# Seeding the score banks in PSUM from ScalarE instead of adding the squares on GpSimd (graph layer with nearest neighbours, one Trainium2 core)

## The chip, the cores and the metric

The kernel is one program on one core of a Trainium2 chip. The metric is the device time of one execution in microseconds. Engines are called by their names or as the profile writes them: PE (TensorE), DVE (VectorE), ACT (ScalarE), POOL (GpSimd), SP (SyncE, which here only issues transfers).

## The reference

N = 8192 rows, 128 features, a sparse adjacency A stored dense (8192 x 8192 float32, 268 MB). Cut to what matters:

```
lap_mul(A, x) = d * (A @ (d * x)),  d = 1/sqrt(row sums of A)
z   = leaky_relu(lap_mul(A, x) @ W1 + b1)
d2  = |z_i|^2 + |z_j|^2 - 2 z_i.z_j            (8192 x 8192)
S   = exp(-sqrt(d2 + 1e-10) / 2), kept only for the 4 largest of each row
out = lap_mul(S + A, x) @ W2 + b2
y   = layernorm(x + out)
```

For row i the four largest S are the four largest scores z_i.z_j - 0.5*|z_j|^2. The kernel never forms S: it computes the score rows, takes the largest eight with their places from each quarter of a row, and then the largest of those.

## The kernel before

The work runs in four stages, one after the other. Pass 1 and pass 2 (to about 1155 us) read A twice, form its row sums and the first product, and leave z transposed in SBUF as two float32r parts `zTh` and `zTl` (8192 columns each), and `sqb`, which holds -0.5*|z_j|^2 for every column j, the same on all 128 partitions.

The score stage (about 1155 to 2665 us) handles 64 tiles of 128 rows, in 8 groups (`GT` = 8). A tile has four quarters of 2048 columns (`NQ`), a quarter has two halves of 1024 (`HW`, `NH` = 8 to a tile). A half lives in two of the four PSUM banks `gb`: even halves in banks 0 and 1, odd halves in banks 2 and 3. Per half PE does six 128x512 matmuls (`score_quarter`, L765 to L767), ACT copies the two banks to the score row in SBUF (`scores`, L556; the row is called `keys`, but it lies in the buffer `y1`, which the profile writes as y), and frees the banks (`gram_free` after an even half, `quarter_ready` after an odd one). When a quarter is there, POOL adds `sqb` to it in place (`add_squares`, L426) and signals `quarter_keyed`; DVE then takes MAX8 of it (`largest`, L1001) and FIND_INDEX8 (`places`, L1006), and signals `quarter_free`, for which ACT waits before it writes the same quarter of the next tile: there is one score row of four quarters.

After a group, DVE turns the top values into squared distances (`distances`, L1040 to L1045) and, spread over the quarters of the next group's tiles, places into row numbers (`place_to_row`, L974 to L989, 14 steps). ACT does square root and exponential (`exp_group`, L575 and L580, each with a table load) after the second tile of the next group, POOL the new degrees (`row_weights`) after its third tile, `scaled_rows` (L453) after the sixth, and the transfer of a table of scaled rows to HBM (`store_table`, L431) after the eighth.

From tile 20 on (`LAG` = 20) PE also does the second A product: after each quarter's scores one block of A (four fp32 matmuls, two instructions each, L783), which DVE adds to `aggT` (L1031). Tiles 0 to 19 have no product. Below, "the first 20 tiles" and "the last 44 tiles" are these two parts.

The tail (from about 2656 us) does the 20 products that are left, gathers the four neighbour rows of each row with 256 indirect transfers issued by POOL (L493), sums them on DVE (L1083, L1085), multiplies by W2 and normalises.

All order is written out by hand: each engine has one program in order, and waits on counting semaphores. Nothing is planned at run time. An instruction behind a waiting one on the same engine waits too.

Of the kernel before, what the change touches and what calls it, by code (L numbers as in the profile page):

```python
# [28 lines left out]
ALU = mybir.AluOpType  # L29
# [17 lines left out]
def gnn_resnorm(nc, x, xT, adjb, W1, b1, W2, b2, out):  # L47
# [73 lines left out]
    with whole:  # L121
# [4 lines left out]
        def sem(name):  # L126
            return whole.enter_context(nc.semaphore(name))
# [59 lines left out]
        sqb_ready = sem("sqb_ready")  # L187
        sqb_done = sem("sqb_done")
        stat_ready = sem("stat_ready")
        gram_free = sem("gram_free")  # L190
        gram_ready = sem("gram_ready")
        quarter_ready = sem("quarter_ready")
        quarter_keyed = sem("quarter_keyed")
        quarter_free = sem("quarter_free")
        knn_step = sem("knn_step")
        top_ready = sem("top_ready")
# [195 lines left out]
        def _(pool):  # L392
# [26 lines left out]
            pool.memset(aggT[:], 0.0).then_inc(agg_zeroed, 1)  # L419


            def add_squares(t):

                for q in range(NQ):
                    pool.wait_ge(quarter_ready, t * NQ + q + 2)
                    pool.tensor_tensor(keys[:, q, :], keys[:, q, :], sqb[:, q * QW:(q + 1) * QW], ALU.add  # L426
                                       ).then_inc(quarter_keyed, 1)

            def store_table(g):
                pool.wait_ge(yw_done, g + 2)  # L430
                pool.dma_start(yw_t[:, ds(g * GT, GT), :], xw_g[:].rearrange("p (t f) -> p t f", f=D)  # L431
                               ).then_inc(yw_stored, 16)
# [17 lines left out]
            def scaled_rows(g):  # L450

                pool.wait_ge(xg_loaded, 16 * (g + 1))
                pool.tensor_tensor(ystage[:], ystage[:], d2_g[:].unsqueeze(2).to_broadcast([P, GT, D]),  # L453
                                   ALU.mult).then_inc(ystage_ready, 1)

            def group(g, first=False):

                with pool.Fori(0, 3) as k:
                    add_squares(g * GT + k)
                if not first:  # L460
                    row_weights(g - 1)
                with pool.Fori(3, 6) as k:
                    add_squares(g * GT + k)
                if not first:
                    scaled_rows(g - 1)
                add_squares(g * GT + 6)
                add_squares(g * GT + 7)
                if not first:
                    store_table(g - 1)

            pool.wait_ge(sqb_done, NB)
            group(0, first=True)
            with pool.Fori(1, NG) as g:
                group(g)
            row_weights(NG - 1)
            store_table(NG - 1)

# [20 lines left out]
        @block.scalar  # L498
        def _(act):

            for count in (gram_free, quarter_ready, ycur_ready):
                act.sem_inc(count, 1)
            for count in y_stored:
                act.sem_inc(count, 16)
            act.wait_ge(consts_loaded, 4 * 16)
# [39 lines left out]
            def stationary(t, par):  # L545
                for dst, src in ((stat_h, zTh), (stat_l, zTl)):
                    ins = act.activation(dst[:, par, :], src[:, ds(t * P, P)].bitcast(F32), ACT.Copy)
                ins.then_inc(stat_ready, 1)

            def scores(t, par, last=False):  # L550
                for h in range(NH):
                    act.wait_ge(gram_ready, t * NH + h + 1)
                    q = h // 2
                    if h % 2 == 0:
                        act.wait_ge(quarter_free, t * NQ + q + 1)
                    ins = act.activation(keys[:, q, (h % 2) * HW:(h % 2 + 1) * HW],  # L556
                                         gb[:, 2 * (h % 2):2 * (h % 2) + 2, :].rearrange("p a b -> p (a b)"),
                                         ACT.Copy)
                    ins.then_inc(gram_free, 1) if h % 2 == 0 else ins.then_inc(quarter_ready, 1)
                    if h == 0 and not last:  # L560

                        stationary(t + 1, 1 - par)
# [45 lines left out]
            act.wait_ge(p2_rows, LONE)  # L608
            load_x(0)
            stationary(0, 0)  # L610
            group(0, False, first=True)
            group(1, False)
            with act.Fori(2, NG - 1) as g:
# [15 lines left out]
            def norm_load(q, par):  # L629
                act.dma_start(xb[:, par], x_t[:, ds(q * GT, GT), :]).then_inc(xb_loaded[par], 16)  # L630

            act.wait_ge(quarter_keyed, NQ * NT)
            act.wait_ge(pool_consts, CONSTS + 1)

            def finish(q, par, more):
# [20 lines left out]
        def _(pe):  # L656
# [95 lines left out]
            pe.sem_inc(prod_ready, IBS)  # L752
            pe.sem_inc(block_used, IBS)

            def score_quarter(t, par, q):

                for h in range(2 * q, 2 * q + 2):
                    if h % 2 == 0:
                        pe.wait_ge(gram_free, t * NQ + q + 1)
                    else:  # L760
                        pe.wait_ge(quarter_ready, t * NQ + q + 1)
                    for c in range(2):
                        bank = gb[:, 2 * (h % 2) + c, :]
                        cols = slice((2 * h + c) * BLK, (2 * h + c + 1) * BLK)
                        pe.matmul(bank, stat_h[:, par, :], zTh[:, cols], start=True, stop=False)  # L765
                        pe.matmul(bank, stat_h[:, par, :], zTl[:, cols], start=False, stop=False)  # L766
                        mm = pe.matmul(bank, stat_l[:, par, :], zTh[:, cols], start=False, stop=True)  # L767
                    mm.then_inc(gram_ready, 1)

            def a_block(s, par, i, tail=False, last=False):  # L770
# [57 lines left out]
                group(g, g - 1, g)  # L828


            pe.wait_ge(quarter_ready, NQ * NT + 1)
            pe.wait_ge(gram_free, NQ * NT + 1)
            x_w2(NG - 1, gb[:, 2:4, :], xt_last)

            def tail_step(s, par, last=False):
# [38 lines left out]
        def _(dve):  # L874
# [118 lines left out]
            def neighbours(g, k, table, first):  # L993

                at = (g * GT + k) * (NQ + 1)
                all8 = cand[:, k % 2, :]

                def largest(q):
                    dve.wait_ge(quarter_keyed, (g * GT + k) * NQ + q + 1)
                    apart(dve)  # L1000
                    dve.max(cand[:, k % 2, q * TOP:(q + 1) * TOP], keys[:, q, :]).then_inc(knn_step, 1)  # L1001

                def places(q):
                    dve.wait_ge(knn_step, at + q + 1)
# [193 lines left out]
```

## Time and profile before

| what | us |
|---|---|
| device time, median of 3 runs | 3045.73 (3041.25 to 3045.87) |
| span of the profiled execution | 3047.7 |
| PE, DVE, POOL, ACT busy in it | 2660.3, 2225.1, 1521.1, 644.2 |
| POOL's additions L426, 256 of them | 1171.4 (4586 ns each) |
| ACT's copies L556, 512 of them | 519.3 (1024 ns each) |
| MAX8 L1001 and FIND_INDEX8 L1006, 256 each | 583.5 and 584.5 |

The page gives no other time of the profiled execution than its span; the span is 2.0 us above the median of the runs. A busy share says how much of the whole span an engine worked; as the stages have different limits, each stage has to be read by itself. Starts of matmuls are recorded, their ends are modelled, so that the pitch from one start to the next is the number to trust.

### The profile page before, as it was taken

What the parts mean: (1) busy time and instruction counts of PE and PEld (TensorE: products, weight loads), DVE (VectorE), ACT (ScalarE), POOL (GpSimd) and SP (SyncE); (2) the same over time, 40 slices, a digit from 0 to 9 for tenths busy, and PEclk for the clock granted to TensorE, in tenths of its full rate; (3) what the DMA queues carried; (4) which work ended last, traced back from release to release, by engine and by line L of the source; (5) the groups of instructions that cost most, each with busy time, mean ns of one, the idle gap of its engine ahead of it and who ended that gap; (6) DMA issues with size and microseconds to landing.
All of it is one profiled execution on the core that took longest, in us unless ns stands there. A gap on an engine that the chain in (4) does not pass through costs nothing. (4 is left out here: it accounts for less than half of the span.)

```text
span 3047.7 us, 25287 instructions
## 1 busy us (share of the span) xinstructions
PE 2660.3 (87%) x7776; PEld 1470.3 (48%) x7776; DVE 2225.1 (73%) x2360; ACT 644.2 (21%) x874; POOL 1521.1 (50%) x629
## 2 busy tenths in 40 slices
PE   0377899999999997767689999999999999998794
PEld 0133344444444445545456666666666666543342
DVE  5888876756331127999998988989989889822376
ACT  0000000000010004444333333333333333300000
POOL 0000000000000008989887777777777777667775
PEclk9788999999999998988899999999999999998897
DMA  9999978776477751000024444444444444598794
GB/s 371 395 395 405 371 311 338 315 291 268 179 252 280 282 205 49 0 7 1 14 78 174 181 174 172 179 165 182 184 175 183 172 179 172 200 355 292 262 338 137
DMA packets 123137, 661.86 MB, mean 217 GB/s; under 512 B 14256, under 2 KB 39344, under 8 KB 47536
## 3 DMA queue, kind: packets, MB, share of 16 engines
q1 hardware_dynamic: 87456, 623.09, 52.5%
q0 software_dynamic: 9344, 20.99, 2.2%
q10 hardware_dynamic: 26256, 16.84, 1.9%
q8 instruction: 34, 0.56, 0.1%
q14 instruction: 47, 0.39, 0.0%
HBM read 652.48 MB, written 8.39 MB: 217 GB/s over the span
## 5 line engine op out<-in xcount | busy, mean ns | idle before, releaser
L426 POOL TENSOR_TENSOR y<-y,sqb 128x2048 f32<-128x2048 f32 x256 | 1171.4, 4586 | 293.4 <-ACT y L556 292.4
L556 ACT ACTIVATE y<-gb 128x1024 f32<-128x1024 f32 x512 | 519.3, 1024 | 918.6 <-PE gb L767 688.8
L1001 DVE MAX8 cand<-y 128x8 f32<-128x2048 f32 x256 | 583.5, 2279 | 90.4 <-POOL y L426 79.2
L783 PE MATMUL pp<-a_ring,ycur 128*128 128x512 f32 x1408 | 632.5, 592 | 0.0
L765 PE MATMUL gb<-zTh,stat_h 128*128 128x512 f32 x1024 | 491.3, 480 | 125.0 <-ACT y L556 123.4
L1006 DVE FIND_INDEX8 cand_at<-cand,y 128x8 uint32<-128x2048 f32 x256 | 584.5, 2283 | 1.5 <-issue 1.5
L889 DVE TENSOR_TENSOR acc<-acc,ring 128x2048 f32<-128x2048 f32 x202 | 463.0, 2292 | 156.3 <-DMA ring<-adjb 154.4
L415 POOL TENSOR_TENSOR d_c<-rs_c,neghalf 128x4 f32<-128x4 f32 x16 | 45.5, 2842 | 769.8 <-ACT rs_c L509 769.8
L766 PE MATMUL gb<-zTl,stat_h 128*128 128x512 f32 x1024 | 415.3, 406 | 0.0
L767 PE MATMUL gb<-zTh,stat_l 128*128 128x512 f32 x1024 | 414.3, 405 | 0.0
L783 PEld LDWEIGHTS pp<-a_ring,ycur 128*128 128x128 f32 x1408 | 265.8, 189 | 267.2 <-issue 253.7
L683 PE MATMUL pp<-ring,y 128*128 128x512 f32 x720 | 332.3, 618 | 41.4 <-ACT d_all L515 22.5
L783 PE MATMUL pp<-a_tail,ycur 128*128 128x512 f32 x640 | 290.1, 614 | 32.2 <-DVE aggT L1031 18.0
L765 PEld LDWEIGHTS gb<-zTh,stat_h 128*128 128x128 f32 x1024 | 200.8, 196 | 236.1 <-ACT y L556 141.0
L683 PE MATMUL gb<-ring,y 128*128 128x512 f32 x592 | 272.7, 615 | 30.4 <-ACT d_all L515 19.6
L493 POOL DMA_INDIRECT rows<-yw_table,idx_c x256 | 249.0, 973 | 93.7 <-issue 80.4
L723 PE MATMUL pp<-ring,y 128*128 128x512 f32 x624 | 274.7, 592 | 0.0
L683 PEld LDWEIGHTS pp<-ring,y 128*128 128x128 f32 x720 | 142.1, 199 | 220.9 <-issue 200.4
L766 PEld LDWEIGHTS gb<-zTl,stat_h 128*128 128x128 f32 x1024 | 201.7, 197 | 74.4 <-issue 40.4
L767 PEld LDWEIGHTS gb<-zTh,stat_l 128*128 128x128 f32 x1024 | 201.2, 197 | 45.1
L783 PEld LDWEIGHTS pp<-a_tail,ycur 128*128 128x128 f32 x640 | 125.8, 199 | 191.2 <-issue 190.6
L683 PEld LDWEIGHTS gb<-ring,y 128*128 128x128 f32 x592 | 116.2, 198 | 176.9 <-issue 164.3
(106 smaller groups left out, 1247.1 us busy)
## 6 DMA issues: line engine op xcount, KB each, us to landing
ring<-adjb SPq DMA_DIRECT2D x308, 1024.0 KB, 9.5
a_ring<-adjb SPq DMA_DIRECT2D x176, 1024.0 KB, 6.5
a_tail<-adjb SPq DMA_DIRECT2D x80, 1024.0 KB, 6.8
aggT<-adjb SPq DMA_DIRECT2D x26, 1024.0 KB, 12.5
ystage<-x ACTq DMA_DIRECT2D x8, 512.0 KB, 8.8
yw_table<-xw_g POOLq DMA_DIRECT2D x8, 512.0 KB, 7.7
rows<-yw_table,idx_c POOLq DMA_INDIRECT x256
xb<-x ACTq DMA_DIRECT2D x8, 512.0 KB, 8.1
```

Of the source, the lines that this page charges most:

```text
L426: pool.tensor_tensor(keys[:, q, :], keys[:, q, :], sqb[:, q * QW:(q + 1) * QW], ALU.add).then_inc(quarter_keyed, 1)
L493: pool.indirect_dma_start(rows4[:, par, k, :], None, yw_table, bass.IndirectOffsetOnAxis(ap=idx_c[:, par, k:k + 1], axis=0)).then_inc(gath ...
L556: ins = act.activation(keys[:, q, (h % 2) * HW:(h % 2 + 1) * HW], gb[:, 2 * (h % 2):2 * (h % 2) + 2, :].rearrange("p a b -> p (a b)"), ACT ...
L683: mm = pe.matmul(banks1[r % BANKS1], y1[:, (jb * TPB + jt) * D:(jb * TPB + jt + 1) * D], slots1[slot][:, jt * BLK:(jt + 1) * BLK], start=( ...
L723: mm = pe.matmul(pp[:, 0, i % 2, :], y1[:, (jb * TPB + jt) * D:(jb * TPB + jt + 1) * D], ring2[:, m % R2, jt * BLK:(jt + 1) * BLK], start= ...
L765: pe.matmul(bank, stat_h[:, par, :], zTh[:, cols], start=True, stop=False)
L766: pe.matmul(bank, stat_h[:, par, :], zTl[:, cols], start=False, stop=False)
L767: mm = pe.matmul(bank, stat_l[:, par, :], zTh[:, cols], start=False, stop=True)
L783: mm = pe.matmul(pp[:, par, c, :], ycur[:, k * D:(k + 1) * D], a[:, jt * BLK:(jt + 1) * BLK], start=(k == 0), stop=(k == GT - 1))
L889: dve.tensor_tensor(acc[:], slots1[before] if k == 1 else acc[:], slots1[slot], ALU.add).then_inc(rows_added, 1)
L1001: dve.max(cand[:, k % 2, q * TOP:(q + 1) * TOP], keys[:, q, :]).then_inc(knn_step, 1)
L1006: dve.max_index(cand_at[:, k, q * TOP:(q + 1) * TOP], cand[:, k % 2, q * TOP:(q + 1) * TOP], keys[:, q, :]).then_inc(quarter_free, 1)
```

## The change

ACT no longer only empties the banks, it also fills them: after it has copied a half out, it copies the 1024 values of `sqb` that belong to the half after next into the same two banks (`seed`), and signals `seeded`. PE waits for that and runs all six matmuls with start=False, so that they add onto what is there. Four matmuls at the beginning of the stage, one for each bank, mark the banks as written (`bits_set`); their values are overwritten by the first seeds. ACT waits for the end of its own copy before the seed that overwrites the banks. DVE waits for `half_ready`, ACT's count of copied halves, instead of `quarter_keyed`. POOL's `add_squares` is gone, and with it the interleaving of POOL's other steps: `row_weights`, `scaled_rows` and `store_table` of a group follow on each other.

```diff
-            def add_squares(t):
-                for q in range(NQ):
-                    pool.wait_ge(quarter_ready, t * NQ + q + 2)
-                    pool.tensor_tensor(keys[:, q, :], keys[:, q, :], sqb[:, q * QW:(q + 1) * QW], ALU.add
-                                       ).then_inc(quarter_keyed, 1)
...
-            pool.wait_ge(sqb_done, NB)
-            group(0, first=True)
-            with pool.Fori(1, NG) as g:
-                group(g)
+            with pool.Fori(0, NG - 1) as g:
+                row_weights(g)
+                scaled_rows(g)
+                store_table(g)
             row_weights(NG - 1)
             store_table(NG - 1)
...
+            def seed(t, h):
+                act.activation(gb[:, 2 * (h % 2):2 * (h % 2) + 2, :].rearrange("p a b -> p (a b)"),
+                               sqb[:, h * HW:(h + 1) * HW], ACT.Copy).then_inc(seeded, 1)
+
             def scores(t, par, last=False):
                 for h in range(NH):
                     act.wait_ge(gram_ready, t * NH + h + 1)
                     q = h // 2
                     if h % 2 == 0:
                         act.wait_ge(quarter_free, t * NQ + q + 1)
-                    ins = act.activation(keys[:, q, (h % 2) * HW:(h % 2 + 1) * HW],
...
-                    ins.then_inc(gram_free, 1) if h % 2 == 0 else ins.then_inc(quarter_ready, 1)
+                    act.activation(keys[:, q, (h % 2) * HW:(h % 2 + 1) * HW],
+                                   gb[:, 2 * (h % 2):2 * (h % 2) + 2, :].rearrange("p a b -> p (a b)"),
+                                   ACT.Copy).then_inc(half_ready, 1)
+                    if h < NH - 2 or not last:
+                        act.wait_ge(half_ready, t * NH + h + 1)
+                        seed(t, (h + 2) % NH)
                     if h == 0 and not last:
                         stationary(t + 1, 1 - par)
...
             stationary(0, 0)
+            act.wait_ge(bits_set, 1)
+            seed(0, 0)
+            seed(0, 1)
...
+            for k in range(4):
+                mm = pe.matmul(gb[:, k, :], zTh[:, 0:P], zTh[:, 0:BLK], start=True, stop=True)
+            mm.then_inc(bits_set, 1)
...
-                    if h % 2 == 0:
-                        pe.wait_ge(gram_free, t * NQ + q + 1)
-                    else:
-                        pe.wait_ge(quarter_ready, t * NQ + q + 1)
+                    pe.wait_ge(seeded, t * NH + h + 1)
...
-                        pe.matmul(bank, stat_h[:, par, :], zTh[:, cols], start=True, stop=False)
+                        pe.matmul(bank, stat_h[:, par, :], zTh[:, cols], start=False, stop=False, skip_group_check=True)
...
-                    dve.wait_ge(quarter_keyed, (g * GT + k) * NQ + q + 1)
+                    dve.wait_ge(half_ready, (g * GT + k) * NH + 2 * q + 2)
```

## Rows read from the trace of the kernel before

**Rows 1.** By stretch: us, busy PE, PEld, DVE, ACT, POOL, PE clock, DMA share, GB/s.
```profile
1161.00:1556.00 395.00, 271.43 (x956) 195.83 (x956) 381.85 (x316) 166.06 (x203) 366.54 (x95) 0.88 0.03 8
1556.00:2656.00 1100.00, 1099.30 (x3628) 676.09 (x3628) 1006.47 (x865) 398.24 (x467) 842.62 (x224) 1.00 0.46 174
```

**Rows 2.** Groups by line, DVE, 1161 to 1556: xcount | busy us, mean ns | idle.
```profile
L987 DVE TENSOR_TENSOR pick<-pick,cand_f 128x256 f32<-128x256 f32 x7 | 12.8, 1822 | 0.0
L1040 DVE SCALAR_TENSOR_TENSOR b1b<-topv,sq_all 128x32 f32<-128x32 f32 x2 | 8.4, 4210 | 0.1
```

**Rows 3.** One line each, whole run: count, duration ns minimum/median/maximum.
```profile
L987 DVE TENSOR_TENSOR pick<-pick,cand_f x32: 400/1779/4771, 1337.3 to 2668.8; 128x256 f32<-128x256 f32 x32
L1040 DVE SCALAR_TENSOR_TENSOR b1b<-topv,sq_all x8: 181/184/6647, 1319.0 to 2663.0; 128x32 f32<-128x32 f32 x8
L1045 DVE CAST cand_f<-cand_at x8: 284/286/4654, 1321.0 to 2663.4; 128x256 f32<-128x256 uint32 x8
L1001 DVE MAX8 cand<-y x256: 2266/2275/2297, 1166.0 to 2656.8; 128x8 f32<-128x2048 f32 x128
L453 POOL TENSOR_TENSOR ystage<-ystage,b1b x7: 1887/1896/1917, 1431.7 to 2605.6; 128x1024 f32<-128x1024 f32 x7
```

**Rows 4.** Order of time, DVE and POOL round 1321 us: start, duration, what.
```profile
1320.96 4.65 DVE L1045 CAST cand_f<-cand_at 128x256 f32<-128x256 uint32 x1
...
1320.89 4.57 POOL L426 TENSOR_TENSOR y<-y,sqb 128x2048 f32<-128x2048 f32 x1 [0.19 <-ACT y L556]
```

**Rows 5.** Order of time, DVE: the small MAX8 that comes once a tile.
```profile
1278.06 0.20 DVE L1020 MAX8 topv<-cand 128x8 f32<-128x32 f32 x1
...
1297.16 0.20 DVE L1020 MAX8 topv<-cand 128x8 f32<-128x32 f32 x1
```

**Rows 6.** Durations of ACT's lines, whole run.
```profile
L556 ACT ACTIVATE y<-gb x512: 1005/1024/1033, 1158.3 to 2651.1; 128x1024 f32<-128x1024 f32 x171
L547 ACT ACTIVATE stat_h<-zTh x64: 296/298/309, 1154.7 to 2605.7; 128x128 fp32r x40, 128x128 fp32r<-128x128 f32 x24
L587 ACT ACTIVATE ycur<-ystage x7: 1052/1061/1062, 1559.1 to 2712.9; 128x1024 f32<-128x1024 f32 x7
```

**Rows 7.** Order of time, begin of the score stage: PE, ACT, DVE.
```profile
1155.38 0.79 PE L765 MATMUL gb<-zTh,stat_h 128*128 128x512 f32 x1 [1.46 <-ACT stat_l L547]
...
1158.33 1.03 ACT L556 ACTIVATE y<-gb 128x1024 f32<-128x1024 f32 x1 [3.09 <-PE gb L767]
...
1165.97 2.29 DVE L1001 MAX8 cand<-y 128x8 f32<-128x2048 f32 x1 [12.87 <-POOL y L426]
```

**Rows 8.** Order of time, PE fills a half at either clock (first, last start).
```profile
1536.91 0.39 PE L765 MATMUL gb<-zTh,stat_h 128*128 128x512 f32 x1
...
1538.04 0.39 PE L767 MATMUL gb<-zTh,stat_l 128*128 128x512 f32 x1
...
1542.30 0.63 PE L765 MATMUL gb<-zTh,stat_h 128*128 128x512 f32 x1
...
1544.43 0.53 PE L767 MATMUL gb<-zTh,stat_l 128*128 128x512 f32 x1
```

**Rows 9.** Order of time, ACT: one quarter of the last 44 tiles; round the two table loads.
```profile
2631.20 1.03 ACT L556 ACTIVATE y<-gb 128x1024 f32<-128x1024 f32 x1 [3.78 <-PE gb L767]
2632.56 1.02 ACT L556 ACTIVATE y<-gb 128x1024 f32<-128x1024 f32 x1 [0.33 <-PE gb L767]
2637.37 1.03 ACT L556 ACTIVATE y<-gb 128x1024 f32<-128x1024 f32 x1 [3.78 <-PE gb L767]
...
1346.96 1.28 ACT L575 ACT_TABLE_LOAD   x1
...
1349.94 1.03 ACT L556 ACTIVATE y<-gb 128x1024 f32<-128x1024 f32 x1
```

**Rows 10.** Order of time, end of the score stage: POOL's last addition.
```profile
2652.16 4.53 POOL L426 TENSOR_TENSOR y<-y,sqb 128x2048 f32<-128x2048 f32 x1 [1.58 <-ACT y L556]
```

**Rows 11.** Longest waits, 2660 us to the end: us in total, times, longest.
```profile
DVE y L1083 <- DMA rows<-yw_table,idx_c: 152.8, 14, 20.6
```

More of the change, by code:

```diff
@@ L189, in gnn_resnorm @@
         stat_ready = sem("stat_ready")
-        gram_free = sem("gram_free")
+        bits_set = sem("bits_set")
+        seeded = sem("seeded")
         gram_ready = sem("gram_ready")
-        quarter_ready = sem("quarter_ready")
-        quarter_keyed = sem("quarter_keyed")
+        half_ready = sem("half_ready")
         quarter_free = sem("quarter_free")
@@ L454, in scaled_rows @@
                                    ALU.mult).then_inc(ystage_ready, 1)
[L456 to L469, printed above, removed]
-            pool.wait_ge(sqb_done, NB)
-            group(0, first=True)
-            with pool.Fori(1, NG) as g:
-                group(g)
+            with pool.Fori(0, NG - 1) as g:
+                row_weights(g)
+                scaled_rows(g)
+                store_table(g)
             row_weights(NG - 1)
@@ L499, in _ @@
         def _(act):
-            for count in (gram_free, quarter_ready, ycur_ready):
-                act.sem_inc(count, 1)
+            act.sem_inc(ycur_ready, 1)
             for count in y_stored:
@@ L555, in scores @@
                         act.wait_ge(quarter_free, t * NQ + q + 1)
-                    ins = act.activation(keys[:, q, (h % 2) * HW:(h % 2 + 1) * HW],
-                                         gb[:, 2 * (h % 2):2 * (h % 2) + 2, :].rearrange("p a b -> p (a b)"),
-                                         ACT.Copy)
-                    ins.then_inc(gram_free, 1) if h % 2 == 0 else ins.then_inc(quarter_ready, 1)
+                    act.activation(keys[:, q, (h % 2) * HW:(h % 2 + 1) * HW],
[4 more added lines that the diff above has]
+                        seed(t, (h + 2) % NH)
                     if h == 0 and not last:
@@ L630, in norm_load @@
                 act.dma_start(xb[:, par], x_t[:, ds(q * GT, GT), :]).then_inc(xb_loaded[par], 16)
-            act.wait_ge(quarter_keyed, NQ * NT)
             act.wait_ge(pool_consts, CONSTS + 1)
@@ L764, in score_quarter @@
                         cols = slice((2 * h + c) * BLK, (2 * h + c + 1) * BLK)
-                        pe.matmul(bank, stat_h[:, par, :], zTh[:, cols], start=True, stop=False)
-                        pe.matmul(bank, stat_h[:, par, :], zTl[:, cols], start=False, stop=False)
-                        mm = pe.matmul(bank, stat_l[:, par, :], zTh[:, cols], start=False, stop=True)
+                        pe.matmul(bank, stat_h[:, par, :], zTh[:, cols], start=False, stop=False, skip_group_check=True)
+                        pe.matmul(bank, stat_h[:, par, :], zTl[:, cols], start=False, stop=False, skip_group_check=True)
+                        mm = pe.matmul(bank, stat_l[:, par, :], zTh[:, cols], start=False, stop=True, skip_group_check=True)
                     mm.then_inc(gram_ready, 1)
@@ L828, in _ @@
                 group(g, g - 1, g)
-            pe.wait_ge(quarter_ready, NQ * NT + 1)
-            pe.wait_ge(gram_free, NQ * NT + 1)
+            pe.wait_ge(half_ready, NH * NT)
             x_w2(NG - 1, gb[:, 2:4, :], xt_last)
```

## Prediction, made before the changed kernel ran

> **What bounds the kernel now.** I read the busy time by stretch first, then the groups by line, then single stretches in order of time, and last the longest waits of the tail. The score stage has two parts with different limits. In the first 20 tiles DVE is busy 381.85 of 395 us; of the rest, 12.9 us is its one wait for the first quarter [rows 1, 7]. PE is at 271 of 395 at a mean granted clock of 0.88. In the last 44 tiles PE is busy 1099.3 of 1100 us at full clock [rows 1], so nothing that DVE, ACT or POOL gives back there can move it. In the tail DVE waits 152.8 us in 14 waits for gathered rows [rows 11]: POOL issues the 256 gathers one behind the other, and they begin only when the last group's table is stored. So the end moves with the moment at which the last score tile is through DVE and POOL.
>
> POOL's additions stand on that path in three places: before DVE's first MAX8, after ACT's last copy, and, less plainly, inside DVE's small operations. L1045, a cast that takes 0.286 us in the median, took 4.65 us when it started 0.07 us after a POOL addition of 4.57 us, and ended with it [rows 3, 4]. L1040 goes from 0.18 to 6.65, L987 from 0.40 to 4.77 [rows 3]. MAX8, in contrast, lies between 2266 and 2297 ns in all 256 cases [rows 3]: the large DVE instructions are not slowed and will not get faster.
>
> **The change part by part.** All in the time of the profiled execution, whose span is 3047.7.
>
> (a) The stretched DVE operations of the first 20 tiles go back to their short form. L987: 12.8 us less 7 x 0.40 = 10.0. L1040: 8.4 less 2 x 0.18 = 8.0 [rows 2, 3]. L1045: one of two at 4.65, less 0.286 = 4.4 [rows 3, 4]. Together 22.4 us, all on the path, because DVE is the bound there and PE's product work, which starts at tile 20, waits for it. In the last 44 tiles the same stretches lie beside PE and are worth nothing. Bounds: 0 if ACT or PE becomes the bound at the old pace, 23 from above. I take -22.4.
>
> By the Trainium skill (SBUF — State Buffer, Who interferes with whom) the pair of ports that DVE and GpSimd share is an exclusive lock, held for the whole instruction, for DVE instructions with two SBUF inputs or in a two-port mode. That rule has a side that speaks against taking all of (a): POOL's other instructions can hold the lock too, and they now run back to back. L453 takes 1.9 us [rows 3]; were a DVE step caught behind one in each of the two groups concerned, 3.8 us would come back and the sum be that much smaller. No row of before shows such a catch alone, and the sum leaves it out.
>
> (b) Start. Before, PE starts the first half at 1155.38, ACT copies it at 1158.33, DVE starts at 1165.97 [rows 7]. Now ACT must seed first. The four marking matmuls (4 x 0.43 at the low clock [rows 8], after z is complete) lie beside ACT's two copies of the stationary tile. The seed takes about 1.05, so PE starts at about 1156.7 and the first half is copied at 1159.7 to 1160.7; then come the next seed (1.1), the two stationary copies (0.5, overlapped; 0.30 each alone [rows 6]) and the odd half's copy (1.0): DVE starts at 1163.4. It starts 2.5 us earlier, since POOL's 4.6 us are gone. As DVE is the bound, -2.5.
>
> (c) ACT's load. The seed is not in the trace: it reads SBUF and writes PSUM, 128x1024 f32. Nearest rows: the same size from PSUM to SBUF, minimum 1.005, median 1.024; from SBUF to SBUF 1.061 [rows 6]. Far above lies POOL's operation of this size, 1.9 [rows 3]. I take 1.06, the nearest row with the same source, and keep 1.0 and 1.9. The new wait of the seed for ACT's own copy: 0.1, between nothing and 0.3. So a half costs ACT 1.02 + 0.1 + 1.06, less 0.1 overlap into the next copy = 2.08; a tile 8 x 2.08 + 0.5 = 17.1 us. DVE needs 19.1 (1297.16 less 1278.06 [rows 5]). ACT stays under it by 2.0 us a tile, and can run ahead by up to three of four quarters; queued behind the waiting seed are the odd half's copy and the stationary tile, which have that lead. PE at full clock fills a half in 1.36 (1538.04 - 1536.91 is five pitches of 0.226), at the low clock in 2.56 (0.43 each [rows 8]), six to a half. Seed end to next copy is about 1.8 at full clock, in the shadow of ACT's work on the other pair of banks (2.08). Price in the first 20 tiles: 0, gained or lost.
>
> (d) Hand-over to the last 44 tiles. A bank pair is given back to PE one seed later than before, after even halves 1.1 us, after odd ones 2.1. PE's last wait for DVE ends that much later: +1.5, between 1.1 and 2.1.
>
> (e) The last 44 tiles. A quarter takes PE 6.17 us (2637.37 - 2631.20 [rows 9]). Count from the even half's copy, E. Before, the odd copy came at E+1.36; now the even seed ends at E+2.2, the odd copy at E+3.2, the odd seed at E+4.3. PE wants the even banks at E+4.6 (it started them 1.6 before E, plus 6.17) and the odd ones 1.4 later, at E+5.95. Cover 2.4 and 1.6 us: nothing is lost. Where ACT also does square root and exponential, it is held from 1346.96 to 1349.94, 3.0 us [rows 9]: the next even copy starts at E+7.4 instead of 6.17, the odd seed ends at E+12.2, and PE wants it at E+12.1. With the transfer that ACT issues there I put 0.2 us on each of the 5 groups: +1.0, between 0 and 5. The first matmul of a bank with start=False instead of True: L766 and L767 already add onto the bank at the same pitch [rows 8], 0. If the cover were gone, each microsecond that ACT's quarter exceeds 6.17 would cost 176 us (44 x 4).
>
> (f) End. ACT's last copy is followed by POOL's 4.53 us [rows 10]; DVE now starts right behind ACT, and the last two halves have no seed. Everything after (distances, exponential, degrees, table, gathers) follows on it: -4.6. Next in line are PE's tail products and DVE's additions; they move with the scores by (a) and (b) and have some slack, since DVE's waits in the tail are for the gathers [rows 11].
>
> (g) POOL's other steps run earlier. Its queue now holds a table store right behind `table_rows` instead of after two more additions; ACT waits for the store a group later, SP's loads wait for PE alone. 0.
>
> Sum: -22.4 - 2.5 + 1.5 + 1.0 - 4.6 = -27.0 us. Span 3020.7; less the 2.0 us by which the median of the runs lies below the span, 3018.7.
>
> **The rivals.**
>
> R1, slower: the seed is dear. If a write from ACT to PSUM costs 1.9, ACT's tile is 8 x (1.02 + 0.1 + 1.9 - 0.1) + 0.5 = 23.9 us, and ACT is the bound of the first 20 tiles: 20 x (23.9 - 19.4) = +90 (19.4: the 19.1 and the small steps). In the last 44 the odd seed would end at E+6.0, just late, and the groups' 3 us would show: 5 x 3 = +15. With -27 from above: about +78, 3124. It decides from a seed of 1.35 us (8 x (1.35 - 1.06) = 2.3 a tile); slower than before in total from about 1.5. For: no row has this direction. Against: the two directions that are there differ by 4%. Chance 0.05.
>
> R2, the first 20 tiles are paced by the loop PE-ACT, not by DVE: at the low clock PE fills 12 matmuls in 5.12 us and with the seed's latency a quarter takes about 5.2, 20.9 a tile against 19.4. Before, the clock was 0.88 there with PE at 69% busy. If it is low half of the time, ACT's lead is eaten and some 0.8 us a tile comes back: 20 x 0.8 = +16, 3035. Low all the time +30, 3049. For: the clock is already granted low in part, and ACT now cuts PE's bursts in two. Against: PE's work and pace stay. The Trainium skill (TensorE: Matmul & The Clock Gate, What's actually happening) calls the throttled clock the default that activity releases; by that rule shorter bursts could grant less, which is this rival. Chance 0.10 for the half, 0.02 for all.
>
> R3, the cover in the last 44 tiles is thinner than (e) has it: waits on register counts inside the loop cost ACT 0.3 instead of 0.1, and PE waits at each exponential and at some quarters, some 0.1 us x 176 = +18: 3037. For: the odd banks' cover is 1.6 us. Against: it needs 0.7 us more per half. Chance 0.07.
>
> R4, (a) is worth less, since the short operations are then caught by something else or ACT's lead is thin: half of 22.4 back, 3030. Chance 0.08.
>
> **How the numbers follow.** Forecast 0.68, its own range 3012 to 3026 ((c) to (e) at their ends; below, 23 + 3.5 + 4.8 is all there is to gain, and a lag of 1.1). R4 and R2's half and R3 reach to 3037; left out are R1 and R2 at full. Range 3011 to 3037. This kernel's measurement can tell 0.2%, 6 us, from no change: faster means under 3039.6. Faster: 0.68, R4 0.08, R2's half 0.10 and 0.04 of R3, 0.90. Same: the other 0.03 of R3. Slower: R1 0.05 and R2 in full 0.02, 0.07.
>
> **What would show it.** L987, L1040 and L1045 in the first 20 tiles at 0.40, 0.18 and 0.29. The seed at 1.0 to 1.1. DVE's first MAX8 7 to 9 us after PE's first score matmul, its tiles 19.1 apart in the first group. PE busy over 99% in the last 44 tiles, starting 22 to 24 us earlier. The last MAX8 of a quarter right behind ACT's copy, and the gathers beginning about 27 us earlier, the rest of the tail as before. Wrong would be: MAX8 waiting for ACT with ACT busy throughout (R1), a clock under 0.8 in the first part (R2), PE waiting for seeds in the last (R3), or a tail that takes longer than before, which would mean that the gathers were not its only limit.

## The result, and the profile after

The changed kernel takes 3011.87 us (median of 4 runs, 3009.82 to 3014.1) against 3043.95 for the kernel before in the same comparison: ratio 0.989, 95% interval 0.9878 to 0.9901, so 30 to 37 us less. A second comparison gave 3014.11 and again 0.989 (0.9873 to 0.9906). I had forecast 3018.7, a gain of 27 us, with 3012 to 3026 as the forecast's own range and 3011 to 3037 as the outer one. The direction and the order of size are right, but the time lies 0.1 us below the forecast's own range and 0.9 us inside the outer one: between the medians the gain is 32.1 us, and it was forecast too small. Of the 6.8 us between forecast and measurement 1.8 are not the gain's: I had counted from 3045.73 for the kernel before, and in the comparison it took 3043.95. The two traces first read differ by 37.0 us (spans 3047.7 and 3010.7), and a second pair by 28.7 (3040.8 and 3012.1), so single executions scatter by several us.

The same stretches as in [rows 1], first 20 tiles and last 44 (columns as there: PE, PEld, DVE, ACT, POOL busy, PE clock):

```profile
1161.00:1530.00 369.00, 269.14 (x959) 173.45 (x958) 360.04 (x316) 327.50 (x360) 8.51 (x16) 0.97 0.03 8
1530.00:2625.00 1095.00, 1093.44 (x3611) 673.08 (x3609) 919.85 (x865) 746.31 (x817) 30.95 (x47) 1.00 0.46 174
```

POOL is empty, ACT has doubled (327.5 of 369), DVE is still the busiest engine of the first part (360 of 369; of its 9 idle us, 0.8 are the end of its first wait and the rest are small gaps between its instructions), PE of the second. PE's clock in the first part went from 0.88 to 0.97.

The small DVE operations (L973, L1026, L1031 were L987, L1040, L1045; compare [rows 3]) and the seed, one line each over the whole run, count and minimum/median/maximum in ns:

```profile
L973 DVE TENSOR_TENSOR pick<-pick,cand_f x32: 403/407/994, 1327.2 to 2639.2; 128x256 f32<-128x256 f32 x32
L1026 DVE SCALAR_TENSOR_TENSOR b1b<-topv,sq_all x8: 183/184/193, 1314.8 to 2633.5; 128x32 f32<-128x32 f32 x8
L1031 DVE CAST cand_f<-cand_at x8: 285/286/289, 1315.2 to 2633.9; 128x256 f32<-128x256 uint32 x8
L529 ACT ACTIVATE gb<-sqb x512: 1011/1028/1030, 1155.5 to 2621.6; 128x1024 f32<-128x1024 f32 x171
```

The start in order of time, against [rows 7]: PE's last transposes (in the kernel before, then in the changed one), from which the start is counted further down, and in the changed kernel PE's four marking matmuls, ACT's seeds, PE's first score matmul, ACT's first copy, DVE's first MAX8.

```profile
1150.04 1.12 PE L704 MATMUL gb<-ident,z_c 128*128 128x128 f32 x4 [4.93 <-DVE sq_all L927]
```

```profile
1149.83 1.12 PE L690 MATMUL gb<-ident,z_c 128*128 128x128 f32 x4 [4.93 <-DVE sq_all L913]
...
1153.20 2.21 PE L742 MATMUL gb<-zTh 128*128 128x512 f32 x4
...
1155.45 1.97 ACT L529 ACTIVATE gb<-sqb 128x1024 f32<-128x1024 f32 x2 [0.42 <-PE gb L742]
1156.53 0.50 PE L752 MATMUL gb<-zTh,stat_h 128*128 128x512 f32 x1 [1.12 <-ACT gb L529]
...
1158.22 1.03 ACT L538 ACTIVATE y<-gb 128x1024 f32<-128x1024 f32 x1 [0.80 <-PE gb L754]
...
1161.78 2.29 DVE L987 MAX8 cand<-y 128x8 f32<-128x2048 f32 x1 [8.88 <-ACT y L538]
```

One quarter of the last 44 tiles on ACT, against [rows 9]; L538 is the copy, L529 the seed. The even half's copy starts at E = 2618.58, the odd seed ends at E+4.1, and ACT then waits for PE.

```profile
2618.58 1.03 ACT L538 ACTIVATE y<-gb 128x1024 f32<-128x1024 f32 x1 [2.08 <-PE gb L754]
2619.64 1.03 ACT L529 ACTIVATE gb<-sqb 128x1024 f32<-128x1024 f32 x1
2620.60 1.01 ACT L538 ACTIVATE y<-gb 128x1024 f32<-128x1024 f32 x1
2621.64 1.03 ACT L529 ACTIVATE gb<-sqb 128x1024 f32<-128x1024 f32 x1
2624.74 1.03 ACT L538 ACTIVATE y<-gb 128x1024 f32<-128x1024 f32 x1 [2.08 <-PE gb L754]
```

PE's products of the score stage in the kernel before and in the changed one: the first starts 25.0 us earlier, and so does the last. The last 44 tiles have not changed by a tenth of a microsecond.

```profile
L783 PE MATMUL pp<-a_ring,ycur x1408: 590/592/603, 1560.9 to 2653.9; 128*128 128x512 f32 x176
```

```profile
L770 PE MATMUL pp<-a_ring,ycur x1408: 589/592/593, 1535.9 to 2628.9; 128*128 128x512 f32 x176
```

The end of the score stage (before: [rows 10]): DVE's last MAX8 of a quarter now starts 1.17 us after the start of ACT's last copy, before 5.78. The kernel before, then the changed one:

```profile
2651.06 1.02 ACT L556 ACTIVATE y<-gb 128x1024 f32<-128x1024 f32 x1 [0.33 <-PE gb L767]
...
2656.84 2.30 DVE L1001 MAX8 cand<-y 128x8 f32<-128x2048 f32 x1 [1.30 <-POOL y L426]
```

```profile
2626.10 1.02 ACT L538 ACTIVATE y<-gb 128x1024 f32<-128x1024 f32 x1 [0.33 <-PE gb L754]
...
2627.27 2.29 DVE L987 MAX8 cand<-y 128x8 f32<-128x2048 f32 x1 [0.72 <-ACT y L538]
```

Then the gathers follow. DVE's waits for them in the changed kernel (total us, count, longest) are the same kind as in [rows 11], 130.8 us against 152.8:

```profile
DVE y L1069 <- DMA rows<-yw_table,idx_c: 130.8, 14, 18.4
```

### The profile page after: what moved, and what is told of

It is laid out like the page before. It is cut to its first block and busy times, and to the rows that moved or that the text cites. A ratio compares the mean times of both kernels' runs of the same rounds, so it can differ in the third digit from the quotient of the medians.

```text
span 3010.7 us, 25396 instructions
## 1 busy us (share of the span) xinstructions
PE 2652.4 (88%) x7780; PEld 1444.9 (48%) x7780; DVE 2118.0 (70%) x2360; ACT 1159.2 (39%) x1386; POOL 347.8 (12%) x373
## 5 line engine op out<-in xcount | busy, mean ns | idle before, releaser
L987 DVE MAX8 cand<-y 128x8 f32<-128x2048 f32 x256 | 585.5, 2287 | 167.5 <-ACT y L538 167.5
L538 ACT ACTIVATE y<-gb 128x1024 f32<-128x1024 f32 x512 | 519.9, 1015 | 371.2 <-PE gb L754 333.7
L875 DVE TENSOR_TENSOR acc<-acc,ring 128x2048 f32<-128x2048 f32 x202 | 463.0, 2292 | 154.7 <-DMA ring<-adjb 152.8
L529 ACT ACTIVATE gb<-sqb 128x1024 f32<-128x1024 f32 x512 | 526.2, 1028 | 16.5 <-PE gb L742 0.4
L753 PE MATMUL gb<-zTl,stat_h 128*128 128x512 f32 x1024 | 404.6, 395 | 0.0
L754 PE MATMUL gb<-zTh,stat_l 128*128 128x512 f32 x1024 | 404.1, 395 | 0.0
L669 PE MATMUL pp<-ring,y 128*128 128x512 f32 x720 | 332.3, 618 | 41.7 <-ACT d_all L492 22.5
L752 PEld LDWEIGHTS gb<-zTh,stat_h 128*128 128x128 f32 x1024 | 194.7, 190 | 241.2 <-ACT gb L529 186.9
L669 PEld LDWEIGHTS pp<-ring,y 128*128 128x128 f32 x720 | 142.2, 199 | 221.0 <-issue 200.2
L753 PEld LDWEIGHTS gb<-zTl,stat_h 128*128 128x128 f32 x1024 | 195.6, 191 | 69.3 <-issue 40.3
L754 PEld LDWEIGHTS gb<-zTh,stat_l 128*128 128x128 f32 x1024 | 194.7, 190 | 42.7
L709 PEld LDWEIGHTS pp<-ring,y 128*128 128x128 f32 x624 | 116.6, 190 | 136.2 <-issue 136.2
```

Source lines behind the costliest of these rows:

```text
L529: act.activation(gb[:, 2 * (h % 2):2 * (h % 2) + 2, :].rearrange("p a b -> p (a b)"), sqb[:, h * HW:(h + 1) * HW], ACT.Copy).then_inc(seed ...
L538: act.activation(keys[:, q, (h % 2) * HW:(h % 2 + 1) * HW], gb[:, 2 * (h % 2):2 * (h % 2) + 2, :].rearrange("p a b -> p (a b)"), ACT.Copy) ...
L669: mm = pe.matmul(banks1[r % BANKS1], y1[:, (jb * TPB + jt) * D:(jb * TPB + jt + 1) * D], slots1[slot][:, jt * BLK:(jt + 1) * BLK], start=( ...
L709: mm = pe.matmul(pp[:, 0, i % 2, :], y1[:, (jb * TPB + jt) * D:(jb * TPB + jt + 1) * D], ring2[:, m % R2, jt * BLK:(jt + 1) * BLK], start= ...
L752: pe.matmul(bank, stat_h[:, par, :], zTh[:, cols], start=False, stop=False, skip_group_check=True)
L875: dve.tensor_tensor(acc[:], slots1[before] if k == 1 else acc[:], slots1[slot], ALU.add).then_inc(rows_added, 1)
```

## The experiments

"First part" below is the time from DVE's first MAX8 to PE's first product, "second part" from there to ACT's last copy, both from the trace. They repeat from one execution to the next: 394.9 and 395.0 in two traces of the kernel before, 374.1 and 374.1 in two of the changed one; the second part is 1090.2 in all four.

| kernel | first part | small DVE operations over their short form | second part | time, us |
|---|---|---|---|---|
| before | 394.9, 395.0 | 22.5 | 1090.2 | 3045 |
| changed | 374.1, 374.1 | 0.6 | 1090.2 | 3011.9, 3014.1 |
| before, without squares | 373.5 | 0 | 1090.1 | 3015.5 |
| changed, POOL's load back | 406.0 | 32.1 | 1090.1 | 3044.8 |
| changed, short POOL load | 373.6 | 0 | 1090.1 | 3011.2 |
| before, additions cut in four | 426.6 | 49 | 1092.6 | 3081.7 |
| before, a gap after each addition | 394.8 | 22.3 | 1090.3 | 3045.4 |
| before, with the marks | 390.0 | 17.8 | 1090.2 | 3040.4 |
| changed, even seeds twice | 419.1 | 0 | 1103.1 | 3072.4 |

The third column is the sum over the small lines of (busy - count x short duration), as in (a). The first column is about 373 plus the third in every row but the last; the cut additions have 4 us more, of which 1.3 are waits for POOL after the first quarter. With the third column taken off, the kernels in which POOL adds the squares have 372.2 to 372.5 (the cut additions aside), those in which it does not 373.4 to 373.9, with or without seeds.

**Both kernels once more.** A second trace of each, unedited.

> The kernel before, unchanged, for a second trace. The two traces so far differ in the tail in two places that the change does not touch: from the issue of the last table store to the copy of the first gather indices 10.1 us before (2671.53 to 2681.67) against 5.8 after, and from the first gather to the first gather of the last block 324.8 us (2682.80 to 3007.56) against 321.3. Theory A (scatter of single executions): this trace shows other values than 10.1 and 324.8, anywhere from 5 to 10 and 320 to 326, while everything up to ACT's last copy repeats within 0.3 us (2651.1). Theory B (the change brings it, because the store now comes 4.6 us sooner after the last scores): 10.1 and 324.8 come back within 0.5 us.

> The changed kernel, unchanged, for a second trace and five more timings. Theory A (scatter): the last copy repeats at 2626.1 within 0.3 us, the store's 5.8 us and the gathers' 321.3 us do not repeat closely. Theory B: both repeat within 0.5 us. Time 3010 to 3013.

The score stage repeats; the tail doesn't. From the issue of the last table store to the first gather indices: 10.1 and 11.6 us before, 5.7 and 9.2 after. From the first to the last gather: 343.9 and 339.0 before, 340.4 and 341.5 after. So theory B in its strict form (values come back within 0.5) is wrong and the gathers' 3.5 us are scatter. For the store the matter is less clear: the kernels in which POOL still adds the squares have 10.1, 11.6, 10.0, 10.0 and 9.1, those without 5.7, 9.2, 7.3, 9.0, 5.6, 5.5 and 9.3 (the idle POOL load of the last two has ended long before the tail). The means differ by some 3 us, the values overlap. The whole stretch from the start of DVE's last MAX8 of a quarter to the end of the execution says the same: 390.9, 387.5, 388.1, 387.3 and 387.9 with POOL's additions, 383.4, 387.8, 385.7, 383.0, 384.3 and 385.9 without (the version with direct transfers, further down, left out), means of 388.3 and 385.0, with an overlap of 0.5 us. That the store, issued 4.6 us sooner after the last scores, meets less of the traffic of the A blocks is possible and not shown.

**The additions taken away, no seeds.** The squares are left out of the scores.

> The kernel before without POOL's additions and without seeds: the squares are left out of the scores. It shows what the removal alone gives and, against the changed kernel, what the seeds cost. Theory (DVE is the bound of the first 20 tiles, PE of the last 44): L987, L1040 and L1045 short at once, 22.4 us; first MAX8 4.7 us earlier than before, at 1161.3; first product 27.1 us earlier than before, at 1533.8, so 2.1 us earlier than in the changed kernel, which is the lag of the seeds; last copy as much earlier; end 31.7 us earlier than before by the trace, about 3010 as a time. Rival (ACT's seeds slow the first 20 tiles by more than their lag): the first product comes more than 4 us before that of the changed kernel. Rival (the gain is PE's better clock with the seeds, not DVE's short operations): the clock of the first part stays at 0.88 here and the first product comes no earlier than 1545.

```diff
-                    pool.wait_ge(quarter_ready, t * NQ + q + 2)
-                    pool.tensor_tensor(keys[:, q, :], keys[:, q, :], sqb[:, q * QW:(q + 1) * QW], ALU.add
-                                       ).then_inc(quarter_keyed, 1)
...
-                    dve.wait_ge(quarter_keyed, (g * GT + k) * NQ + q + 1)
+                    dve.wait_ge(quarter_ready, (g * GT + k) * NQ + q + 2)
```

Measured 3015.45 us, ratio to before 0.9899 (0.9882 to 0.9915): the removal gives all of the gain, and 512 seeds, 526 us of ACT, cost nothing that the time shows. The first part is 373.5 us, 0.6 less than with seeds; I had expected a lag of 1.5 to 2.1. Even the 0.6 is not a lag of the seeds: in the changed kernel one L973 took 0.99 us instead of 0.40, started 1.18 us after the beginning of a POOL operation of 1.90 us (L446) and ended 0.27 us after its end. Without the squares and the seeds the clock of the first part was 0.92, and the small operations were short: both rivals fall.

**POOL's load brought back, off the path.**

> The changed kernel, with POOL doing additions of the old size again in the first 19 tiles (a multiplication of the still zero accumulator by sqb, 128x2048, paced as the additions were), which nobody waits for until tile 20. It brings back POOL's load and its hold of the shared pair of ports, not its place in the chain to DVE. Theory (stretched small DVE operations are (a)): L973, L1026, L1031 are stretched up to 4.6 us again, the first product comes 15 to 27 us later than in the changed kernel (1535.9), at 1551 to 1563 (how many are caught depends on the phase), first MAX8 unchanged at 1161.8; time +15 to +27, about 3033. Rival (what was gained was POOL's latency in the chain from ACT to DVE, not its ports): the small operations may be stretched, the first product stays within 3 us of 1535.9 and the time within 4 us of the changed kernel.

```diff
+            def idle_adds(t):
+                for q in range(NQ):
+                    pool.wait_ge(half_ready, t * NH + 2 * q + 2)
+                    if t:
+                        pool.wait_ge(agg_idle, (t - 1) * NQ + q + 1)
+                    pool.tensor_tensor(aggT[:, q * QW:(q + 1) * QW], aggT[:, q * QW:(q + 1) * QW],
+                                       sqb[:, q * QW:(q + 1) * QW], ALU.mult).then_inc(agg_idle, 1)
```

3044.84 us, ratio to before 0.9999: the whole gain is gone, though nobody waits for POOL. The first part is 31.9 us longer than in the changed kernel, and the groups by line account for it (busy us, mean ns, over the first part):

```profile
L1053 DVE SCALAR_TENSOR_TENSOR b1b<-topv,sq_all 128x32 f32<-128x32 f32 x2 | 18.4, 9183 | 0.1
L1000 DVE TENSOR_TENSOR pick<-pick,cand_f 128x256 f32<-128x256 f32 x7 | 13.2, 1881 | 0.0
...
L996 DVE TENSOR_TENSOR pick<-iota_c,top_f 128x256 f32<-128x256 f32 x7 | 6.5, 929 | 0.0
```

18.0 + 10.4 + 3.7 = 32.1. It is more than I expected (15 to 27), because both L1053 (10.62 and 7.74 us) waited for more than one POOL instruction. That the loss is as large as the whole gain of the change is chance: the start and the end of the stage keep what they had gained, and the stretches are 10 us more than in the kernel before. The idle operations work on `aggT` and `sqb`, which DVE does not touch in this part, so the two engines need not work on the same data. In order of time, DVE and then POOL:

```profile
1313.58 10.62 DVE L1053 SCALAR_TENSOR_TENSOR b1b<-topv,sq_all 128x32 f32<-128x32 f32 x1
...
1301.46 22.69 POOL L455 TENSOR_TENSOR aggT<-aggT,sqb 128x2048 f32<-128x2048 f32 x5
```

The row began earlier than this view shows it; its back-to-back operations end at 1324.15, the DVE operation at 1324.20.

**The same with short operations.** As above with `q * QW:q * QW + BLK`, 512 columns.

> The changed kernel, with idle POOL operations in the first 19 tiles as in the run that brought POOL's load back, but of 512 columns, 1.3 us per quarter of 4.7 instead of 4.6. They never stand back to back. Theory (what costs is POOL's hold of the shared ports, in proportion to how long its unbroken rows are): no stretch over 1.7 us, the first part 374.1 + 2 to 6 us, the time 3012 to 3018; with the long operations it was 406.0 and 3045. Rival (the mere presence of a POOL instruction per quarter, its semaphore or its write to the accumulator costs the 32 us): the first part over 395.

3011.21 us, ratio to before 0.9879. No operation is stretched at all:

```profile
L1053 DVE SCALAR_TENSOR_TENSOR b1b<-topv,sq_all x8: 183/186/194, 1315.6 to 2633.7; 128x32 f32<-128x32 f32 x8
```

I had allowed 2 to 6 us, so this is below what the theory gave. POOL's instruction starts when ACT's copy has ended and is over 1.3 us later, and most small DVE operations, L1053 among them, met none. Four did start while one was running, 0.09, 0.56, 1.17 and 1.19 us after its start, and took 0.41 us all the same; two of the POOL instructions took 1.64 and 1.66 us instead of 1.28:

```profile
1361.94 0.41 DVE L996 TENSOR_TENSOR pick<-iota_c,top_f 128x256 f32<-128x256 f32 x1
```

Why these four were not held is open. The rival (an instruction per quarter is enough) falls.

**The additions cut in four.**

> The kernel before, with each of POOL's additions cut into four of 512 columns. If a DVE operation has to wait for the end of the POOL instruction that holds the ports, no stretch can be longer than about 1.2 us plus its own length; the rest is as before, with POOL's load slightly up (4 x 0.06). Theory: L987, L1040, L1045 at most 1.7 us, sum of the stretches in the first 20 tiles 22.4 to about 6, first product 14 to 18 us earlier than before (1545), time about 3029. Rival (the stretch is sharing of bandwidth or of the whole queue of additions): the sum of the stretches stays within 5 us of 22.4 and the time within 5 us of before.

```diff
+                    for v in range(4):
+                        ins = pool.tensor_tensor(keys[:, q, v * BLK:(v + 1) * BLK], keys[:, q, v * BLK:(v + 1) * BLK],
+                                                 sqb[:, q * QW + v * BLK:q * QW + (v + 1) * BLK], ALU.add)
+                    ins.then_inc(quarter_keyed, 1)
```

3081.68 us, ratio 1.0119 (1.0091 to 1.0147): slower, where my theory promised 16 us less and the rival no change. Both were wrong. A piece takes 1.29 us in the median, and back to back the pieces start 1.24 us apart (16 in 19.81 us), so a quarter costs POOL 4.95 us where it took 4.6 before and DVE needs 4.8 (19.1 / 4). POOL falls behind DVE and has more quarters queued when a small operation comes (DVE, then POOL in order of time):

```profile
1325.20 14.43 DVE L1042 SCALAR_TENSOR_TENSOR b1b<-topv,sq_all 128x32 f32<-128x32 f32 x1
...
1319.77 19.81 POOL L427 TENSOR_TENSOR y<-y,sqb 128x512 f32<-128x512 f32 x16
```

POOL's row, of which the view shows the last 16, ends at 1339.58, the DVE operation at 1339.63. An operation of 0.18 us stood 14.4 us behind 1.3 us instructions. It ended when POOL ran out of quarters, which DVE itself had stopped freeing. Other operations of the same run did slip in between two pieces (0.9 us), so the end of a POOL instruction is sometimes enough. The kernel before has such cases too: this L987 ended at 1379.26, in the middle of a row of three additions that went on to 1388.20.

```profile
1376.15 3.11 DVE L987 TENSOR_TENSOR pick<-pick,cand_f 128x256 f32<-128x256 f32 x1
```

```profile
1374.38 13.82 POOL L426 TENSOR_TENSOR y<-y,sqb 128x2048 f32<-128x2048 f32 x3
```

What decides between the two is not shown.

**A gap after each addition.**

> The kernel before, with one more wait on POOL: each addition waits for the end of the one before it, which leaves a gap of 0.15 to 0.3 us between two additions where they ran back to back. In the kernel before and in the two kernels with POOL's load changed, the longest stretches of the small DVE operations ended with a whole row of back-to-back POOL operations (14.43 us under 12 additions of 1.3 us). Theory (DVE gets the ports only when POOL pauses): no stretch longer than one addition, 4.8 us; L1040's two, 1.8 and 6.6, become at most 4.8 each; the first part (first MAX8 to first product, 394.9 us) gets 0 to 8 us shorter, not to be told from nothing in the time. Rival (a DVE operation can get in at any end of a POOL instruction, and the long ones have another cause): a stretch over 5 us is still there.

```diff
                     pool.wait_ge(quarter_ready, t * NQ + q + 2)
+                    pool.wait_ge(quarter_keyed, t * NQ + q + 1)
```

3045.38 us, ratio 0.9998. The longest stretch in the first part is 4.53 us:

```profile
1317.57 2.23 DVE L1042 SCALAR_TENSOR_TENSOR b1b<-topv,sq_all 128x32 f32<-128x32 f32 x1
...
1319.93 4.53 DVE L1046 CAST top_f<-top_at 128x32 f32<-128x32 uint32 x1
```

So a pause does let DVE in, as the theory has it, but the next small operation is caught by the next addition, and the sum stays (22.3 us).

**The marks alone.**

> The kernel before, with the four marking matmuls alone added ahead of the first scores (their values are overwritten). In the changed kernel the first fill ran at a pitch of 0.23 us from the first matmul, before at 0.43 for eleven matmuls; that made the first MAX8 1.7 us earlier than forecast. Theory (the four matmuls bring PE's clock up sooner): first copy 1.0 to 1.4 us earlier than 1158.3 although PE starts no earlier, first MAX8 at 1164.6 to 1165.0, the first product and the time 1 to 1.4 us earlier (not to be seen in the time). Rival (the seeds' wait between marks and scores, or chance, did it): pitch 0.43 in the first half again, first copy within 0.3 us of 1158.3 or later.

```diff
+            for k in range(4):
+                pe.matmul(gb[:, k, :], zTh[:, 0:P], zTh[:, 0:BLK], start=True, stop=True)
```

```profile
1150.05 2.22 PE L756 MATMUL gb<-zTh 128*128 128x512 f32 x4
...
1152.07 0.66 PE L768 MATMUL gb<-zTh,stat_h 128*128 128x512 f32 x1
...
1153.91 1.03 ACT L556 ACTIVATE y<-gb 128x1024 f32<-128x1024 f32 x1 [2.03 <-PE gb L770]
```

From the last transposes (PE at 1146.69) to the first copy it is 7.22 us, against 8.29 in both traces of the kernel before: 1.07 us earlier, as the theory has it. The matmuls then start 0.23 apart from the second on; in the kernel before the first eight of these pitches were 0.43 or more (not eleven, as I had written before the run), and only then 0.23 to 0.27. The time, 3040.42, ratio 0.9986 (0.9976 to 0.9995), moved more than that, because in this run the small operations met POOL at other moments and the stretches were 17.8 us instead of 22.5; that is luck, not the marks' merit.

**Even seeds twice.**

> The changed kernel, with the seed of each even half done twice (the same values), which adds 1.03 + 0.1 us to ACT on every quarter. ACT's tile goes from 16.5 to about 21.0 us (it is 8 x (1.02 + 1.03) + 0.4 now, with four more of 1.13). Theory (the engine with the longest tile sets each part): the first 20 tiles become ACT-bound, 21.0 against 19.3, the first product comes 20 x 1.7 = 34 us later, 28 to 38; the last 44 tiles stay PE-bound, because the odd seed ends at E+5.2 and PE wants it at E+5.95; only the five exponentials show, 1 to 1.3 us each; total +35 to +45, about 3050. Rival (the seeds are on PE's chain everywhere): the last 44 tiles lengthen too, by 0.2 us or more a quarter, 35 us or more on top. Rival (ACT's load is free up to PE's tile): nothing changes in either part.

```diff
+                        if h % 2 == 0:
+                            at = (h + 2) % NH
+                            act.activation(gb[:, 0:2, :].rearrange("p a b -> p (a b)"),
+                                           sqb[:, at * HW:(at + 1) * HW], ACT.Copy).then_inc(first_seed, 1)
+                            act.wait_ge(first_seed, t * (NH // 2) + h // 2 + 1)
                         seed(t, (h + 2) % NH)
```

3072.38 us, 58 to 61 more than the changed kernel, where I had expected some 40. ACT's tile is 20.67 us (expected 21.0) and sets the first part, which grows by 45.0, not 28 to 38. A likely account, not tested by itself: an ACT-bound part has none of the lead of most of a tile that ACT has over DVE otherwise, and pays both exponentials. As an estimate that is 20 x 20.67 + 2 x 3.0 = 419.4 (measured 419.1; the agreement to 0.3 is partly luck, as the tile after each exponential is also 1.7 and 0.8 us longer). The second part grows by 12.9, of which PE's waits for seeds are 8.1; nothing like the rival's 35. The price of R1 was thus right in kind, too small in size.

**A faster version.** The tail is bound by the gathers, and of the four nearest rows of each row the nearest is the row itself, whose table rows lie in order.

> The changed kernel, with one more edit in the tail: the nearest neighbour of a row is the row itself, so those rows come by one plain transfer per step from the table instead of four of the sixteen indirect ones. Theory (POOL's issue of the gathers sets the tail): a step costs POOL 12 x 1.25 + 1.0 + 1.2 = 17.2 instead of 20.9 us, 16 steps 59 us less; then PE's products (20 x 13.7 = 274 us from 2632 plus their output products) become the bound at about 2632 + 274 + 8 x 1.9 + the reload of ycur, so the end comes 35 to 55 us earlier, 2957 to 2977. Rival (the tail is bound by HBM traffic or by DVE, the waits for gathers only follow): less than 15 us, above 2997. Everything up to the last copy is unchanged.

```diff
+                    pool.dma_start(rows4[:, par, 0:4 * KNN:KNN, :], yw_t[:, ds((s + par) * 4, 4), :]
+                                   ).then_inc(gathered[par], 16)
                     for k in range(4 * KNN):
+                        if k % KNN == 0:
+                            continue
```

2956.2 us (2955.84 to 2957.96), ratio to before 0.9704 (0.9688 to 0.972), 56 to 58 us less than the changed kernel. That is 0.8 us below the range I had given (2957 to 2977). Up to the last copy nothing changes (374.1 and 1090.2). Whether PE's products are what limits the tail now, as I had expected, is not shown. DVE's waits for gathered rows go from 130.8 us to 61.5, and first to last gather from 340.4 us to 278.0:

```profile
L475 POOL DMA_INDIRECT rows<-yw_table,idx_c x192: 940/945/1291, 2653.7 to 2931.7; - x192
```

## Why the prediction was right in kind and too small

The mechanism was right. What failed is the size of terms: (b), the start, forecast at -2.5 and measured at -4.0; (e), the last 44 tiles, forecast at +1.0 and measured at 0.0; (d), the hand-over, forecast at +1.5 and measured at +0.6; and the tail behind the score stage, which I had put at nothing and which is some 3 us shorter. With them fell my bound for all there is to gain (23 + 3.5 + 4.8, less a lag of 1.1, is 30.2 us): the medians differ by 32.1.

By its own steps, in the first pair of traces:

- (a) forecast -22.4. The stretches went from 22.5 to 0.6 us, and the first part without squares and without seeds is 21.4 us shorter (22.5 less the 1.1 by which the rest of the first part is longer). The experiment with POOL's load back shows the cause: the load alone, with nobody waiting for it, brings stretches of 32 us back. Right. One reading under it was not: of the 12.9 us of DVE's first wait only 5.0 lie in the 395 us of [rows 1]; the other 8 us of idle time there are small gaps between DVE's instructions. No term rested on it.
- (b) forecast -2.5: the first mis-sized term. From the last transposes (PE at 1150.04 and 1149.83) to the first MAX8 it is 15.93 us before and 11.95 after, so -4.0. I had the first fill at the low clock, 2.95 us after PE's start; it took 1.69. The marking matmuls, which I priced at nothing, had brought the clock up (granted 1.00 in the first 1.7 us of the fill, before 0.50); alone they give 1.07 us. The Trainium skill (TensorE: Matmul & The Clock Gate, What's actually happening) says that activity releases the throttle; by that rule the marks would raise the clock, and the trace agrees. I had used it for a rival against the change and missed that the change adds activity at the start.
- (c) forecast 0: right. The seed is 1.028 us in the median (I took 1.06) and a half costs 2.01 (2.08).
- (d) forecast +1.5, measured +0.6 (374.1 against 373.5), and that is the one L973 caught behind POOL's L446, of which I had warned under (a), not the seeds. Mis-sized.
- (e) forecast +1.0, measured 0.0: mis-sized too. The odd seed ends at E+4.1, not E+4.3, enough to hide the exponential too.
- (f) forecast -4.6, measured -4.6.
- (g) forecast 0: right as far as the score stage goes; for the tail see below.

These make -21.4 - 4.0 + 0.6 + 0.0 - 4.6 = -29.4 us against the forecast of -27.0, in terms that repeat. The interval of the runs is 30 to 37 us, which 29.4 just misses, in the second comparison 29 to 39. Between 29.4 and the 32.1 of the medians lie the table store, on average some 3 us sooner, and the scatter of the tail. I had said that the rest of the tail would stay as before. In the traces without POOL's additions it is 3.3 us shorter in the mean; by what way the change would do that is open.

The rivals: the seed was not dear (R1), the clock rose to 0.97 instead of falling (R2), PE never waited for a seed in the last 44 tiles (R3), and nothing but one L446 of POOL, for 0.6 us, caught the short operations (R4). The part of the argument that did not hold is one on which no term rested: that a stretch ends with the POOL instruction that holds the ports. The Trainium skill (SBUF — State Buffer, Who interferes with whom) has the lock last for the whole instruction; in these runs one DVE operation stood behind up to a dozen of them. The measurement decides: the stretch can last until POOL's unbroken row ends, and it can also end with the instruction under way. The experiments show that POOL's work stretches DVE's small operations; that it does so through the shared ports is not separated from other ways by any run here.

## What to carry to other kernels

Where small VectorE operations show a maximum far above their median, look at what GpSimd does at that moment: here long GpSimd work cost VectorE's small operations up to the rest of its unbroken row, even if nobody waited for it, while MAX8 and FIND_INDEX8 ran on untouched (at most 2.30 us in all 256 cases of each). Cutting that work into pieces made it worse here, where the pieces together took longer than the whole (4.95 us against 4.6); moving it to an engine with free time (here ACT, from 36% to 68% busy in the last 44 tiles at no cost) or shortening it helped. How much the receiving engine can take is its longest tile against that of the bound in each part: the limit lay between 16.5 and 20.7 us a tile here.

## What the runs showed of the hardware that I had not expected

- A VectorE operation of 0.18 us stood 14.43 us behind GpSimd instructions of 1.3 us, and ended 0.05 us after the last of them.
- Four 128x512 matmuls ahead of the scores brought the pitch of the first half's matmuls from 0.43 to 0.23 us, which is 1.07 us at the first copy.
- ScalarE writes 128x1024 from SBUF to PSUM in 1.028 us, as fast as it copies from PSUM to SBUF (1.015 to 1.024), while PE works on other banks.
- About the same total of PE work in the first part (269 and 271 us) was granted 0.97 instead of 0.88 of the clock when its bursts came by halves instead of quarters. The length of the part goes with it as well, but does not do it alone: by quarters 0.92 in 373.5 us (without squares) and 0.87 in 394.9, by halves 0.97 in 374.1 and 0.94 in 406.0 (POOL's load back).
